# Routed expert layers of a graph network: pair blocks of 256 instead of 512, the last layer's weights held on chip, four fetch buffers instead of two

**Profile.** The page is one execution under the profiler, slowest core; times in us unless marked ns, Lnnn a source line. Parts: engine busy times, 40 slices in busy tenths (PEclk is TensorE's granted clock), DMA queues, the critical chain, the costliest instruction groups (busy, mean ns, idle before and its releaser), DMA issues. The chain is left out here.

```text
span 3073.9 us, 43892 instructions
## 1 busy us (share of the span) xinstructions
PE 2233.9 (73%) x12743; PEld 1686.6 (55%) x12744; DVE 1752.6 (57%) x4284; ACT 1109.5 (36%) x2048; POOL 569.4 (19%) x897
## 2 busy tenths in 40 slices
PE   5877886694683924774779359975588888569998
PEld 1233444353571513664349258863477777458887
DVE  7998885315346064445224745534777787545554
ACT  0244774101431002553124125631323323147765
POOL 2332331000302021563100126640100000000000
PEclk6798887796896966887899669986799999679999
DMA  1112343310001202443310125531212221000001
GB/s 42 52 69 119 154 171 130 118 69 5 23 4 70 104 4 90 138 135 112 137 62 1 40 90 156 157 100 49 89 55 70 83 67 50 11 12 21 21 21 34
DMA packets 134696, 225.35 MB, mean 73 GB/s; under 512 B 18141, under 2 KB 101342, under 8 KB 134420
## 3 DMA queue, kind: packets, MB, share of 16 engines
q1 hardware_dynamic: 121159, 187.11, 17.9%
q0 software_dynamic: 13392, 36.33, 4.1%
HBM read 146.00 MB, written 77.39 MB: 73 GB/s over the span
## 5 line engine op out<-in xcount | busy, mean ns | idle before, releaser
L2193 DVE SCALAR_TENSOR_TENSOR att_masked<-dinv_row,att_thr,x_feat 128x512 fp32r<-128x512 f32 x400 | 278.0, 747 | 109.8 <-PE att_ps L2305 94.7
L318 PE MATMUL count_ps<-hot_key,hot_lo 128*128 128x320 f16 x960 | 282.9, 356 | 50.0 <-DVE hot_key L300 28.9
L2305 PE MATMUL att_ps<-att_xl_parts,att_masked 128*128 128x260 f32 x1600 | 267.9, 314 | 58.4 <-DVE att_masked L2193 55.6
L1914 DVE TENSOR_TENSOR e_h_low<-x_feat,e_h_high 128x512 fp32r<-128x512 f32 (+1 forms) x240 | 169.5, 709 | 244.9 <-ACT e_h_high L1839 244.9
L299 DVE TENSOR_SCALAR hot_lo<-o_tok,key_stage 128x128 f16<-128x128 f16 x960 | 260.4, 271 | 48.2 <-POOL key_stage L281 45.0
L300 DVE TENSOR_SCALAR hot_key<-o_tok,key_stage 128x320 f16<-128x320 f16 x960 | 284.9, 297 | 0.2 <-issue 0.2
L797 PE MATMUL g_ps<-g_at,g_y 128*128 128x512 f16 x1170 | 261.7, 386 | 29.5 <-DMA g_at<-counts_t_high 23.9
L2305 PEld LDWEIGHTS att_ps<-att_xl_parts,att_masked 128*128 128x128 f32 x1600 | 223.9, 202 | 101.3 <-DVE att_masked L2193 75.4
L1838 ACT ACTIVATE x_feat<-e_hps,e_b 128x512 f32<-128x512 f32 (+1 forms) x240 | 177.6, 740 | 202.0 <-issue 99.5
L318 PEld LDWEIGHTS count_ps<-hot_key,hot_lo 128*128 128x128 f16 x960 | 97.6, 102 | 223.6 <-DVE hot_key L300 205.8
L797 PEld LDWEIGHTS g_ps<-g_at,g_y 128*128 128x128 f16 x1170 | 115.6, 99 | 173.2 <-DMA g_at<-counts_t_high 24.9
(11 more groups left out here) (469 smaller groups left out, 5103.5 us busy)
## 6 DMA issues: line engine op xcount, KB each, us to landing
g_at<-counts_t_high SPq DMA_DIRECT2D x12, 2560.0 KB
x_feat<-counts_high SPq DMA_DIRECT2D x40, 640.0 KB, 4.1
e_w_in<-in_L_ffn_W SPq DMA_DIRECT2D x34, 512.0 KB
counts_t_high<-turn_high SPq DMA_DIRECT2D x20, 640.0 KB, 3.0
counts_t_low<-turn_low SPq DMA_DIRECT2D x20, 640.0 KB, 4.2
counts_high<-row_high SPq DMA_DIRECT2D x20, 640.0 KB, 3.0
counts_low<-row_low SPq DMA_DIRECT2D x20, 640.0 KB, 4.1
e_w_in<-in_L_ffn_expert_w SPq DMA_DIRECT2D x45, 256.0 KB
```

Of the source, the lines that this page charges most:

```text
L318: pe.matmul(acc[:, q % 4, 0:KW], hot_lo[:, j, :], hot_key[:, j, :], start=False, stop=False, skip_group_check=True).then_inc(slot_free, 1)
L1914: dve.tensor_tensor(h_parts[i][1][:, v % 2, f, 0:w], h_sb[i][:, f, 0:w], h_parts[i][0][:, v % 2, f, 0:w].bitcast(F32), ALU.subtract).then_ ...
L2193: dve.scalar_tensor_tensor(S[:, n % RING, :], EL[:, it % 2, u - 1, :], thr[:, t, h:h + 1], A[:, t, :], ALU.is_gt, ALU.mult).then_inc(maske ...
L2305: mm = pe.matmul(ps[:, n % 2 * TB + q, 0:PW], side[:, q * P:(q + 1) * P], moving, start=(t == 0), stop=(t == NT - 1))
```

**Old kernel.**

| | us |
|---|---|
| median of 3 runs (3052.78 to 3055.44) | 3053.35 |
| the profiled execution | 3075.53 |
| its span, first to last instruction | 3073.9 |
| mean granted TensorE clock in the span, share of full | 0.838 |
| block part of e1, from POOL's first fetch to the sum part's first load | 215.8 |
| block part of e3, the same | 253.6 |

**Reference program.**

```
# layer 1: 6 experts, three matrices 256x256 each
rh = relu(features @ router_w1 + router_b1)
top_w, top_i = top_k(softmax(rh @ router_w2 + router_b2), 2)
h1 = relu(features @ W1[e] + b1[e]);  h2 = relu(h1 @ W2[e] + b2[e]);  out = h2 @ W3[e] + b3[e]
# layer 3 (L2_ffn): 8 experts, 256x512 and 512x256
h = gelu(xn @ W1[e] + b1[e]);  y_e = h @ W2[e] + b2[e]
# both: sum of the two chosen experts' outputs with the softmax of their two scores
```

**Change tried.** Both calls get RB = 256 and held = True, `x_rows` gets four buffers, and POOL's fetches run NH + 4 blocks ahead of its stores. With that NBK becomes 25 in e1 and 27 in e3. In the router part SP issues the loads of the last layer's weights, two in flight, each further one after POOL has made the low part of the one two before, and only then the load of the last bias, which has a semaphore of its own now and which nobody but SP waits for. ACT's splits are cut in two halves, one before the turned biases are copied, one after the exponentials.

```diff
@@ phase_routed, SP
-                        sp.dma_start(r.bo_sb[:, :, :].rearrange("p e d -> p (e d)"),
-                                     bout.rearrange("e d -> (e d)").partition_broadcast(P)).then_inc(rows_in, 16)
                         if held:
                             for e in range(EX):
                                 if e >= 2:
                                     sp.wait_ge(held_low, e - 1)
                                 sp.dma_start(r.w_stage[NH][:, e % 2, :, :], rows(mats[NH][e, :, :])).then_inc(held_in[e % 2], 16)
+                        sp.dma_start(r.bo_sb[:, :, :].rearrange("p e d -> p (e d)"),
+                                     bout.rearrange("e d -> (e d)").partition_broadcast(P)).then_inc(bo_in, 16)
                         sp.wait_ge(known, 1)
...
-                        sp.wait_ge(rows_in, 16 * (NH + 1))
+                        sp.wait_ge(bo_in, 16)
@@ PE
-                        pe.wait_ge(rows_in, 16 * (NH + 1))
+                        pe.wait_ge(rows_in, 16 * NH)
@@ ACT
+                        def split_held(lo, hi):
+                            for e in range(lo, hi if held else lo):
+                                act.wait_ge(held_in[e % 2], 16 * (e // 2 + 1))
+                                act.activation(r.w_parts[NH][0][:, e, :, :], r.w_stage[NH][:, e % 2, :, :],
+                                               ACT.Copy).then_inc(held_high, 1)
+
+                        split_held(0, EX // 2)
                         for i in range(NH):
...
                             act.activation(what, what, ACT.Exp).then_inc(exped, 1)
+                        split_held(EX // 2, EX)
                         act.wait_ge(hot_high, 1)
                         act.activation(highs[:, :, 0, :], hit[:, :, :], ACT.Copy, scale=m.part_no[:, 0:1]).then_inc(hot_part, 1)
-                        if held:
-                            for e in range(EX):
...
@@ routed_blocks
-    XB = YB = 2
+    XB, YB = 4, 2
...
-                ahead = NH + 2
+                ahead = NH + XB
@@ program (e1, e3)
-                                  i["L1_ffn_expert_b3"], ACT.Relu, BLK, False, i["L1_ffn_router_w1"], i["L1_ffn_router_b1"]),
+                                  i["L1_ffn_expert_b3"], ACT.Relu, BLK // 2, True, i["L1_ffn_router_w1"], i["L1_ffn_router_b1"]),
...
-                                  [i["L2_ffn_W1"], i["L2_ffn_W2"]], [i["L2_ffn_b1"]], i["L2_ffn_b2"], ACT.Gelu, BLK, False),
+                                  [i["L2_ffn_W1"], i["L2_ffn_W2"]], [i["L2_ffn_b1"]], i["L2_ffn_b2"], ACT.Gelu, BLK // 2, True),
```

More of the change, by code:

```diff
@@ L1132, in phase_routed @@
         sem(f"{name}_{s}") for s in ("loaded", "dve", "want_exp", "exped", "logits", "pe_hid", "act_hid", "consts"))
-    counted, ranked, hot_high, hot_part, hot_low, ordered, rows_in, bias_turned, known = (
+    counted, ranked, hot_high, hot_part, hot_low, ordered, rows_in, bias_turned, known, bo_in = (
         sem(f"{name}_{s}") for s in ("counted", "ranked", "hot_high", "hot_part", "hot_low", "ordered", "rows_in",
-                                     "bias_turned", "known"))
+                                     "bias_turned", "known", "bo_in"))
     held_in = [sem(f"{name}_held_in{i}") for i in range(2)]
@@ L1306, in _ @@
                             act.activation(what, what, ACT.Exp).then_inc(exped, 1)
+                        split_held(EX // 2, EX)
                         act.wait_ge(hot_high, 1)
                         act.activation(highs[:, :, 0, :], hit[:, :, :], ACT.Copy, scale=m.part_no[:, 0:1]).then_inc(hot_part, 1)
-                        if held:
-                            for e in range(EX):
-                                act.wait_ge(held_in[e % 2], 16 * (e // 2 + 1))
-                                act.activation(r.w_parts[NH][0][:, e, :, :], r.w_stage[NH][:, e % 2, :, :],
-                                               ACT.Copy).then_inc(held_high, 1)
                     @block.vector
```

**Effect.** The kernel now needs 2.9% less time.

The changed kernel takes 2963.84 us (median of four executions, 2962.96 to 2964.69) beside 3053.07 of the kernel before (3046.68 to 3055.44). The ratio is 0.9711, with a 95% interval of 0.9694 to 0.9728: 89 us are gone. The forecast was 2938, the range 2905 to 2995. So sign and range were right, and the gain was forecast 26 us too large. The profiled execution has 2963.95 us and a span of 2962.3.

The account below looks back on a forecast made before the run. PE was taken to wait every second step for fetches queued behind stores. Savings of 69 us in e1 and 62 in e3, less 8 for meshing, 5 register operand, 3 router, give 115: 3053.35 - 115 = 2938 us, range 2905 to 2995.

Parts of the forecast that it names:

- The mechanism: Blocks of e1 and e3: fetches queue behind an earlier block's stores, so PE waits every second step, 42.3 and 28.8 us.
- differences only: Whole kernel: savings taken from the profiled execution's stages, 3075.53 us in all, then subtracted from 3053.35.
- The new block parts: Blocks: e1 147 us paced by POOL, saving 69; e3 192 us paced by PE, saving 62.
- steps that do not mesh: Blocks of e1 and e3: 8 us lost, some 3% of 280 us of steps.
- the register operand: PE's held last-layer matmuls: register addressing costs 0.2 us a block in e3, nothing in e1; 5 us.
- the first store: Start of blocks: e1 24 us, after fetch issues for seven blocks (19) and four short steps; e3 22 us.
- weight traffic nothing new: Held last weights: no added weight traffic, e1 reading 25 x 2 + 6 matrices instead of 45.
- The router parts: Router part: POOL's 27.4 us of low parts mostly hidden, DVE held up some; cost 3 us, bounds -2 and +27.
- B: Blocks: ACT at 6.1 us a block paces e1, handing over slows e3; 2968, up to 3000 us; chance 0.20.
- C: Blocks of e1: PE falls to 1.2 GHz because POOL makes it wait each step; +107, some 3045 us; chance 0.04.
- D: Held matmuls issue at 0.47 instead of 0.120 us: 3255 us, chance 0.07; milder form 2995, chance 0.03.
- y_rows' two buffers: Blocks: DVE waits for stores of block b-2, which land in about 3.2 us, inside POOL's 5.4 a block.

Follow-up runs that it names:

- e1: Not a run: one of the kernel's two routed parts (router part, then blocks); its block part took 215.8 us in the profiled kernel before, 157 us in the changed kernel.
- e3: Not a run: the other routed part (router part, then blocks); its block part took 253.6 us in the profiled kernel before, 190 us in the changed kernel.
- kernel before with marks: The kernel before plus a POOL mark after its last store waits and one tiny instruction each of POOL, ACT and DVE starting the sum part: 3054.52 us.
- e5_before_xb4: The kernel before with four buffers of fetched rows, filled NH + 4 steps ahead; blocks stay at 512 places, no weights held: 3016.64 us, ratio 0.9879.
- e7_unheld: The changed kernel with the last layer's weights loaded and split for every block instead of held: 2959.25 us, ratio 0.9693.
- e2_y4: The changed kernel with four buffers of result rows in e1 instead of two; e3 keeps two: 2961.03 us, ratio 0.9705.

**Why the prediction was right, and where it was 26 us off.**

**The mechanism** held. The fetch queued behind the stores was what PE waited for, the deeper queue removed it, and neither part would have done it alone. Four buffers alone gave 36 us (3052.50, the kernel before beside it, less 3016.64) and narrow, held blocks with the old depth lost 28, but together they gave 89. The pace of the earlier trace rows halves with the width, but so does the step that has to hide the same chain of store, fetch and landing.

**The base was an untypical execution.** This is the term that failed: "e1's block part now ... 215.8 us" and "e3's ... 253.6". The prediction saw that the profiled execution was 22 us above the median and took "differences only", which would be sound if the 22 us lay outside what the change replaces. They lay inside. The windows of the kernel before with marks, a second execution of it:

```profile
1215.46:1412.38 196.92, 152.04 (x840) 133.74 (x840) 100.13 (x120) 114.38 (x179) 121.73 (x120) 0.88 0.47 131
1804.50:2039.63 235.13, 212.67 (x1360) 193.23 (x1360) 119.47 (x102) 136.72 (x188) 147.45 (x135) 0.95 0.49 143
```

Its block parts are 202.1 and 240.6. The prediction subtracted its 339 us for the new parts from 469.4, where 442.7 was typical: 26.7 us too much gain. What the profiled execution had more shows in PE's rows. Its windows from first fetch to last store, and what PE waited for in e1 beside the earlier trace rows (kernel before, profiled execution):

```profile
1215.08:1425.75 210.67, 155.85 (x840) 136.19 (x840) 100.11 (x120) 112.53 (x179) 124.61 (x120) 0.86 0.42 123
...
1815.12:2063.25 248.13, 218.28 (x1360) 197.55 (x1360) 119.71 (x102) 136.56 (x188) 147.55 (x135) 0.93 0.47 135
...
PE e_tps L1478 <- issue: 5.4, 1, 5.4
...
PE e_hps L1491 <- ACT e_h_high L1544: 3.7, 2, 3.2
```

In e1 PE waited 47.7 us ahead of its transposes (42.3 and the 5.4 for which the profile names no releaser) for 41.4 in the second execution, 3.7 for ACT for nothing there, and was busy 3.8 us longer at a slightly lower clock: 13.8, the whole difference. In e3 it waited 28.8 for 22.9 and was busy 5.6 us longer: 11.5 of 13.0. Why rows, ACT and clock were worse in that execution is not known. That it is no property of the kernel is shown by the second execution, whose time lies among the others (3054.52), and by the 36 us of e5_before_xb4, which fit its block parts. Its fetch waits, 41.4 and 22.9 us, are close to the earlier trace rows, so the argument that rested on them stands.

The profiled execution also lists waits of ACT for nothing that the profile shows ("issue"), 22.3 us at L1530 and 8.3 at L1543 in e1, which the second one and the changed kernel's do not have above 0.3 us. They look like the lost time, but the greater part is not:

```profile
ACT e_x_high L1530 <- PE e_tps L1478: 22.8, 6, 9.6
ACT e_x_high L1530 <- issue: 22.3, 4, 7.9
...
1326.10 1.02 ACT L1530 ACTIVATE e_x_high<-e_tps 128x1024 fp32r<-128x1024 f32 x1 [2.98 <-issue]
```

This activation starts 0.03 us after PE's eight transposes end (1324.10 + 1.97), and the other three of the 22.3 us start within 0.04 of such an end, as those do that are put down to PE. The line waited 45.1 us in all, and 47.1 in the second execution. Only the name of the releaser is missing. At L1543 ACT did wait longer in all (28.7 us under four names for 15.8), and once it began 1.92 us after PE's last matmul had ended, in the 3.7 us that PE waited for it.

**The new block parts** were forecast at 147 + 192, and 8 for steps that do not mesh and 5 for the register operand, 352 in all; measured 347.2. In the single terms: the first store came 22.0 and 20.4 us after the first fetch (24 and 22 forecast, with the wrong reason); e1's other issues took 124.2 for 115, of which 5 are POOL's issues at 1.11 instead of 1.05 us and most of the rest its waits for DVE; e3's 26 steps took 158.0 for 163, 6.08 each, so the 5 us of the register operand were nothing, and nothing was lost in meshing; the exits took 22.7 for 14.8 (5.2 + 3 and 5.2 + 1.35), though the prediction carried's 5.2 over as if leaving the part could not change. One premise was wrong without harm: the held weights were to cost "weight traffic nothing new", but 56 matrices are read in e1 instead of 45, and e1's DMA rate rose from 131 GB/s in the second execution to 172. With weights not held it is 208, and the blocks are hardly longer (160.6 us).

**The router parts** cost 8.3 us (51.5 + 54.1 less 48.8 + 48.6), for 3 forecast inside bounds of -2 and +27. Here the prediction weighed a rule against a median: the Trainium skill (SBUF — State Buffer, SBUF: two separate sides) lets DVE and GpSimd lock each other out for a whole instruction, but, which the prediction left out, it names the DVE operations that take part: those in a two-port mode and those with two inputs in SBUF. The rows above agree. L1344, L1347 and L1368 read two SBUF tiles; the first two lasted until POOL's instruction ended, and L1368 ended 2.26 us behind POOL's (1757.40 and 1755.14), nearly its own 2.41 later; the reductions L1343 and L1346 read one and passed. L1359 reads one tile and was caught too, and so was the cast L1362 in the other execution of the changed kernel (2.26 us for 0.18); whether by their mode no row shows. Four of some forty steps were hit in e3. That is how 0.406 as the median and 2.49 as the largest go together: a median says that most steps are free, and the loss is the rest of POOL's instruction for each that is hit. The estimate would have been a count of them, each at most one instruction of POOL: four of up to 2.33 us bound e3's loss by 9.3 us, where the rows show 6.9. (The prediction's 27.4 us of new work on POOL add up to 27.3.)

**The account**: 26.7 (base) + 5.3 (router parts) - 4.8 (block parts) - 3.4 (the program behind e3's block part, 1004.4 us for 1007.8 in the run with marks; 1005.2 in the profiled execution, so this is no effect of the change) is 23.8; the other 2 us are rounding and what single executions differ from the medians.

**The rivals.** B (ACT exposed, 2968) gave nearly the measured time and was not the cause: in e1 POOL paces, and e7_unheld shows that the last layer's split in every block fits beside it. C is excluded by the clock of 0.96, D by the pace of 0.12 at L1511. The point against C, that short waits leave the clock alone, held. The claim that y_rows' two buffers suffice because stores land "inside 5.4" was wrong as put, since DVE did wait 30.8 us, and right in its effect, for e2_y4 bought 3 us at most.

**What to carry to other kernels.**

When the profiled execution is off its median, find the excess before taking stages from it: a second profile of the same kernel settles in which stages it lies. A wait for which the profile names no releaser is not lost time by that alone: compare all waits of its line between the two profiles, and when it ended with what the other engines had just finished. Narrower blocks and a deeper fetch queue are one change: the head start is counted in time, not in blocks, so halving the block without deepening the queue can lose more than the padding saves. Work put on POOL beside a chain of small DVE steps is not free; put it where DVE waits, or ask whether it is needed at all, as the held weights here were not.

**What the runs showed of the hardware.**

- DVE instructions of 8 to 64 columns (L1344, L1347, L1359) that met a POOL subtraction of 1024 columns (2.33 us) lasted until it ended: 1.33, 1.95 and 2.31 us for 0.22, 0.17 and 0.18 without it. Reductions beside them were not held up. A POOL subtraction that began behind a DVE instruction with two inputs in SBUF (L1365, 2.41 us) took 4.29 us.
- Matmuls of 256 columns start every 0.12 us whether their moving operand has a fixed address or one from a register.
- Over e3's blocks, PE at a mean granted clock of 0.87 was busy 193.65 us with the 1404 matmuls that took it 170.01 at 0.96.
- Leaving a part in which POOL issued some hundred indirect DMAs took 8.5 to 9.1 us after POOL's last work with narrow blocks (100 and 108 issues) and 2.6 to 2.9 with wide ones (120 and 136), reproducible to 0.1 us, where an empty part took 0.3. With four fetch buffers the wide blocks' way from last store to next load grew from 5.2 and 5.5 us to 7.1 and 6.8 at the same number of issues. So it is not the number of issues, nor DMA traffic, of which none was seen in the gap; what it is stays open.
